# Top-8 attention of 4 sequences as one pipeline over 32 tiles, with its layer norm inside

**Profiler page.** The page is one execution under the profiler, slowest core; times in us unless marked ns, Lnnn a source line. Parts: engine busy times, 40 slices in busy tenths (PEclk is TensorE's granted clock), DMA queues, the critical chain, the costliest instruction groups (busy, mean ns, idle before and its releaser), DMA issues.

```text
span 4630.2 us, 166550 instructions
## 1 busy us (share of the span) xinstructions
PE 4285.4 (93%) x68635; PEld 2983.8 (64%) x68635; DVE 3690.3 (80%) x6994; ACT 3307.1 (71%) x9579; POOL 2155.5 (47%) x914
## 2 busy tenths in 40 slices
PE   5999997767999999999999999999999999999995
PEld 4888874444666666666566665666666666566663
DVE  5777776567999779897799977989779897698975
ACT  3666653336888668887688876888768887688872
POOL 0000001005666446664476644766447674466642
PEclk9999997998999999999999999999999999999997
DMA  1000000002322213232132321223212322132331
GB/s 58 1 2 1 2 8 12 0 2 59 80 75 76 71 43 79 72 80 71 43 78 73 80 71 43 76 75 77 74 41 75 78 75 76 38 76 71 78 82 49
DMA packets 222940, 257.47 MB, mean 56 GB/s; under 512 B 92550, under 2 KB 121248, under 8 KB 221024
## 3 DMA queue, kind: packets, MB, share of 16 engines
q1 hardware_dynamic: 218016, 244.64, 20.2%
q10 hardware_dynamic: 4160, 2.10, 0.2%
HBM read 27.59 MB, written 4.19 MB: 7 GB/s over the span
## 4 chain that ended last, share of the span: by engine, by line
PE 48%; POOL 14%; DVE 10%; issue 9%; ACT 2%; DMA 0%; POOLq 0%; ACTq 0%; DVEq 0%
PE ps L994 15%; PE ps L1089 6%; PE ps L1058 5%; PE ps L1100 5%; POOL arena L939 4%; POOL arena L934 4%; POOL arena L943 3%; PE ps L1032 3%; PE ps L1128 2%; PE ps L1118 2%; PE ps L1119 2%; PE ps L1068 2%; PE ps L1038 2%; DVE arena L1383 2%; DVE arena L1368 2%
## 5 line engine op out<-in xcount | busy, mean ns | idle before, releaser
L1250 ACT ACTIVATE arena<-ps,arena 128x64 f32<-128x64 f32 x3072 | 1197.4, 419 | 303.0 <-DVE arena L1397 302.9
L994 PE MATMUL ps<-Wqkv,XS 128*128 128x512 f32 x2320 | 1190.3, 624 | 22.3 <-ACT arena L1238 11.4
L947 POOL TENSOR_TENSOR arena<-arena 128x1024 f32<-128x1024 f32 x193 | 454.0, 2352 | 893.5 <-DVE arena L1368 893.5
L1250 ACT ACTIVATION_READ_ACCUMULATOR arena<-ps,arena 128x1 f32 x3072 | 674.6, 220 | 0.0
L939 POOL TENSOR_TENSOR arena<-arena,half 128x16 f32<-128x16 f32 x193 | 564.3, 2924 | 70.8 <-ACT arena L1250 33.8
L1089 PEld LDWEIGHTS ps<-arena 64*64 64x64 f32 x24576 | 399.6, 135 | 297.2 <-issue 296.1
L934 POOL TENSOR_TENSOR arena<-arena,half 128x16 f32<-128x16 f32 x194 | 562.6, 2900 | 29.9 <-DVE arena L1377 29.9
L994 PEld LDWEIGHTS ps<-Wqkv,XS 128*128 128x128 f32 x2320 | 377.6, 193 | 263.9 <-issue 221.8
L1374 DVE TENSOR_REDUCE floored<-arena 128x16 f32<-128x1024 f32 x387 | 469.6, 1213 | 43.8 <-ACT arena L1222 43.7
L943 POOL TENSOR_TENSOR arena<-arena 128x1024 f32<-128x1024 f32 x193 | 453.8, 2351 | 96.9 <-DVE arena L1368 96.9
L1222 ACT ACTIVATE arena<-ps 128x1024 f32<-128x1024 f32 x387 | 408.8, 1056 | 97.8 <-PE ps L994 97.5
(11 more groups left out here) (170 smaller groups left out, 7700.2 us busy)
## 6 DMA issues: line engine op xcount, KB each, us to landing
arena<-arena SPq DMA_DIRECT2D x1158, 128.0 KB
arena<-arena SPq DMA_DIRECT2D x770, 64.0 KB, 2.0
Wqkv<-in_L_ffn_Wqkv SPq DMA_DIRECT2D x7, 1536.0 KB, 6.0
XT<-X SPq DMA_DIRECT2D x48, 128.0 KB
XT<-X SPq DMA_DIRECT2D x48, 127.0 KB
Wo<-in_L_ffn_Wo SPq DMA_DIRECT2D x7, 512.0 KB, 4.0
W<-in_L_ffn_W SPq DMA_DIRECT2D x7, 341.0 KB
X<-in_L_attn_x SPq DMA_DIRECT2D x4, 512.0 KB, 6.1
```

Of the source, the lines that this page charges most:

```text
L947: nc.gpsimd.tensor_tensor(out=D_qk[:, 0, :], in0=D_t1[:, 0, :], in1=D_t2[:, 0, :], op=ALU.add).then_inc(d_q, 1)
L994: return nc.tensor.matmul(ps[:, 2 * j + c, :], XS[:, t * P:t * P + P], Wqkv[:, at], start=True, stop=True)
L1250: ins = nc.scalar.activation(D_p[:, 64 * at:64 * at + 64], ps[:, 6 + e, 64 * c:64 * c + 64], ACT.Exp, bias=D_bias[:, at:at + 1], scale=D_r ...
```

**Old kernel.**

| | us |
|---|---|
| median of 3 runs | 4625.67 (4622.23 to 4631.16) |
| the profiled execution | 4631.98 |
| its span in the profile | 4630.2 |
| top-8 stage, from the trace | 808.5 to 1031.5, 223.0 |
| layer norm `ln3` with its barriers, from the trace | 1031.5 to 1061.2, 29.7 |
| TensorE matmul busy, whole span | 4285.4 (93%) |
| VectorE busy, whole span | 3690.3 (80%) |
| ScalarE busy, whole span | 3307.1 (71%) |
| GpSimd busy, whole span | 2155.5 (47%) |

**Task.**

```python
sim = jnp.einsum('btd,bsd->bts', x, x) / math.sqrt(D)      # similarity of the tokens
causal = jnp.tril(jnp.ones((T, T), dtype=bool), k=-1)      # strictly earlier tokens
sim_m = jnp.where(causal[None], sim, neg)
vals, idx = jax.lax.top_k(sim_m, K)                        # 8 most similar earlier tokens
A = zeros.at[b, t, idx].max(valid)                         # adjacency
...
# softmax of (x W_q^T)(x W_k^T)^T / sqrt(32) over the kept tokens gives weights of x (the messages);
# the first token takes the mean of its sequence;
# out = x + scale * gelu(gain * (mix * x + (1 - mix) * messages) + bias); then a layer norm
```

**Patch.**

- The four loops over the sequences become straight-line code over 32 items, item i being tile i % 8 of sequence i // 8. The buffers for queries, keys, probabilities, turned probabilities, base term and the sum ahead of the GELU are doubled; `XT` is read in place.
- TensorE's two score products become two steps with a wait each: `similar` waits only for the selection of the tile before, `attend` for its masked maximum.
- The message of item i - 1 is issued behind the turned probabilities of item i.
- Projections and mean of the next sequence are issued at tiles 5 and 6 of this one.
- The base term moves from VectorE to GpSimd.
- Base addition, GELU, update and layer norm of a sequence are issued among tiles 0 to 4 of the next one; `ln3` and one barrier go. The norm is written into `X` in place, with no ScalarE copy. Some memsets on GpSimd move behind the last barrier, and the scaling of the rope tables ahead of the stage.

```diff
-            with pe.Fori(0, B) as b:
-                def scores(t):
-                    n = (t + 1) * P
-                    if t:
-                        pe.wait_ge(c_rep, TB * b + t)
-                        pe.wait_ge(c_sc, TB * b + t)
...
+            def similar(i):
+                if i:
+                    pe.wait_ge(c_rep, i)
+                b, t = i // TB, i % TB
+                scores(i, 0, XT[:, i * P:i * P + P], XT[:, b * N:b * N + N], c_sim)
+
+            def attend(i):
+                b, t = i // TB, i % TB
+                if i:
+                    pe.wait_ge(c_sc, i)
+                if t == 0:
+                    pe.wait_ge(c_q, b + 1)
+                    pe.wait_ge(c_k, b + 1)
+                scores(i, 2, C_q[0:DHEAD_C, b % 2, t * P:t * P + P], C_k[0:DHEAD_C, b % 2, :], c_score)
...
+            for i in range(ITEMS):
+                b, t = i // TB, i % TB
+                if i + 1 < ITEMS:
+                    similar(i + 1)
+                    attend(i + 1)
+                turn(i)
+                if i:
+                    message(i - 1)
+                if b and t == 4:
+                    turn_x(2 * b - 2)
+                    turn_x(2 * b - 1)
+                if b + 1 < B:
+                    if t == 5:
+                        project(b + 1, 0, c_q_ps)
+                    if t == 6:
+                        project(b + 1, 1, c_k_ps)
+                        mean(b + 1)
+            message(ITEMS - 1)
+            turn_x(2 * B - 2)
+            turn_x(2 * B - 1)
...
+            for i in range(ITEMS):
+                b, t = i // TB, i % TB
+                probabilities(i)
+                keep_turned(i)
+                if b and t == 1:
+                    activate(b - 1)
+                if b and t == 4:
+                    keep_x(2 * b - 2)
+                    keep_x(2 * b - 1)
+                if b + 1 < B:
+                    if t == 5:
+                        keep_queries(b + 1)
+                    if t == 6:
+                        keep_keys(b + 1)
...
-                steps.add(nc.vector.tensor_tensor(C_base, x, gm[:, None, 0, :].to_broadcast([P, TB, P]), ALU.mult))
                 steps.wait()
-                steps.add(nc.vector.tensor_tensor(C_base, C_base, rows[:, None, 1, :].to_broadcast([P, TB, P]), ALU.add))
...
+            select(0)
+            for i in range(ITEMS):
+                b, t = i // TB, i % TB
+                if i + 1 < ITEMS:
+                    select(i + 1)
+                if i:
+                    blend(i - 1)
+                if b and t == 0:
+                    add_base(b - 1)
+                if b and t == 1:
+                    update(b - 1)
+                if b and t == 2:
+                    centre(b - 1)
...
+            blend(ITEMS - 1)
+            add_base(B - 1)
+            update(B - 1)
+            centre(B - 1)
...
+        def c_pool(pool):
+            def base(b):
+                if b >= 2:
+                    pool.wait_ge(c_pre, b - 1)
+                to = C_base[:, b % 2, :, :]
+                nc.gpsimd.tensor_tensor(out=to, in0=X[:, b * TB:b * TB + TB, :], in1=gm[:, None, 0, :].to_broadcast([P, TB, P]), op=ALU.mult).then_inc(c_base, 1)
+                pool.wait_ge(c_base, 2 * b + 1)
+                nc.gpsimd.tensor_tensor(out=to, in0=to, in1=rows[:, None, 1, :].to_broadcast([P, TB, P]), op=ALU.add).then_inc(c_base, 1)
+
+            base(0)
+            base(1)
+            for b in range(B):
+                for g in (2 * b, 2 * b + 1):
+                    pool.wait_ge(c_var, g + 1)
+                    nc.gpsimd.tensor_tensor(out=rstd[:, g % 2, :], in0=ve[:, g % 2, :], in1=half[:, 0:GT], op=ALU.pow).then_inc(c_rstd, 1)
+                if b + 2 < B:
+                    base(b + 2)
...
-            nc.gpsimd.memset(D_kT[:, :, :, :], 0.0)
-            nc.gpsimd.memset(D_vw[:, 0, 0, :], 0.0)
-            nc.gpsimd.memset(E_own[:, 0:4 * GTOK], 1.0)
-            ln_pool(pool, "ln3")
...
             pool.wait_ge(s_wload, 48)
             scale_rope()
+            c_pool(pool)
             barrier(pool)
+            nc.gpsimd.memset(D_vw[:, 0, 0, :], 0.0).then_inc(d_zero, 1)
+            nc.gpsimd.memset(D_kT[:, :, :, :], 0.0)
+            nc.gpsimd.memset(E_own[:, 0:4 * GTOK], 1.0)
```

More of the change, by code:

```diff
@@ new lines, in build @@
+        C_p = carve(2 * N).rearrange("p (u k) -> p u k", u=2)
+        C_pT = carve(2 * N).rearrange("p (u t q) -> p u t q", u=2, t=TB)
+        C_base = carve(2 * N).rearrange("p (u t d) -> p u t d", u=2, t=TB)
+        C_pre = carve(2 * N).rearrange("p (u t d) -> p u t d", u=2, t=TB)
+        C_mean = carve(P)
+        C_top = carve(8)
+        C_max = carve(2 * TB)
+        C_nmax = carve(2 * TB)
+        C_rs = carve(2 * TB)
+        C_r = carve(2 * TB)
+        (c_q_ps, c_k_ps, c_q, c_k, c_sim, c_score, c_rep, c_sc, c_max, c_p, c_pT_ps, c_pT, c_msg, c_used, c_mean, c_pre, c_gelu, c_scaled,
+         c_base, c_x, c_var, c_rstd, c_xn, c_xT_ps, c_xs, c_zero) = (
+            sem("c_" + x) for x in ("q_ps", "k_ps", "q", "k", "sim", "score", "rep", "sc", "max", "p", "pT_ps", "pT", "msg", "used", "mean",
+                                    "pre", "gelu", "scaled", "base", "x", "var", "rstd", "xn", "xT_ps", "xs", "zero"))
@@ new lines, in build, with first_columns, project, scores @@
+        ITEMS = T
+        XM = XT[:, 0:COLS].rearrange("p (t d) -> p t d", t=T)
+        def first_columns(buf):
+            return buf[64:128, 0:COLS].rearrange("p (b n) -> p b n", n=N)[:, :, 0:1]
+        def c_tensor(pe):
+            def project(b, j, done):
+                if j == 0:
+                    if b:
+                        pe.wait_ge(c_pT, TB * b - 2)
+                else:
+                    pe.wait_ge(c_q, b + 1)
+                    if b:
+                        pe.wait_ge(c_pT, TB * b - 1)
+                for c in range(2):
+                    ins = nc.tensor.matmul(ps[0:DHEAD_C, 4 + c, :], wqkT[:, j, :], XT[:, b * N + c * 512:b * N + c * 512 + 512], start=True, stop=True)
+                ins.then_inc(done, 1)
+            def scores(i, lo, lhsT, rhs, done):
+                n = (i % TB + 1) * P
+                for c0 in range(0, n, 512):
+                    c1 = min(n, c0 + 512)
+                    nc.tensor.matmul(banks(lo, 2)[:, c0:c1], lhsT, rhs[:, c0:c1], start=True, stop=(c1 < n))
+                nc.tensor.matmul(banks(lo, 2)[:, n - P:n], identb[:, :], mask_causal[:, :], start=False, stop=True).then_inc(done, 1)
+            def similar(i):
[8 more added lines that the diff above has]
+                if t == 0:
+                    pe.wait_ge(c_q, b + 1)
+                    pe.wait_ge(c_k, b + 1)
+                scores(i, 2, C_q[0:DHEAD_C, b % 2, t * P:t * P + P], C_k[0:DHEAD_C, b % 2, :], c_score)
+            def turn(i):
+                b, t = i // TB, i % TB
+                pe.wait_ge(c_p, i + 1)
+                if i:
+                    pe.wait_ge(c_pT, i)
+                pe.wait_ge(c_k, b + 1 + (t == TB - 1 and b + 1 < B))
+                if t == TB - 2 and b + 1 < B:
+                    pe.wait_ge(c_q, b + 2)
+                for k in range(t + 1):
+                    ins = nc.tensor.transpose(banks(4, 2)[:, k * P:(k + 1) * P], C_p[:, i % 2, k * P:(k + 1) * P], ident[:, :])
+                ins.then_inc(c_pT_ps, 1)
+            def message(i):
+                b, t = i // TB, i % TB
+                pe.wait_ge(c_pT, i + 1)
+                if i:
+                    pe.wait_ge(c_used, i)
+                for k in range(t + 1):
+                    ins = nc.tensor.matmul(ps[:, 6, 0:P], C_pT[:, i % 2, k, :], X[:, b * TB + k, :], start=(k == 0), stop=(k == t))
+                ins.then_inc(c_msg, 1)
+            def mean(b):
+                if b:
+                    pe.wait_ge(c_used, TB * (b - 1) + 1)
+                if b > 1:
+                    pe.wait_ge(c_xs, 2 * (b - 1))
+                for k in range(TB):
+                    ins = nc.tensor.matmul(ps[:, 7, 0:P], first_mean[:, :], X[:, b * TB + k, :], start=(k == 0), stop=(k == TB - 1))
+                ins.then_inc(c_mean, 1)
+            def turn_x(g):
+                pe.wait_ge(c_xn, g + 1)
+                if g:
+                    pe.wait_ge(c_xs, g)
+                pe.wait_ge(c_used, TB * (g // 2) + 1 + (TB if g // 2 + 1 < B else 0))
+                for j in range(GT):
+                    ins = nc.tensor.transpose(ps[:, 7, j * P:(j + 1) * P], X[:, GT * g + j, :], ident[:, :])
+                ins.then_inc(c_xT_ps, 1)
+            similar(0)
+            project(0, 0, c_q_ps)
+            project(0, 1, c_k_ps)
+            mean(0)
+            attend(0)
+            for i in range(ITEMS):
[4 more added lines that the diff above has]
+                turn(i)
+                if i:
+                    message(i - 1)
[11 more added lines that the diff above has]
+            turn_x(2 * B - 1)
@@ L632, in c_scalar, with keep_queries, keep_keys @@
         def c_scalar(act):
```

(155 more changed lines are left out.)

66 lines of the change are left out of this document (11 added, 55 removed).

**Effect.** The edit saved 1.0% of the run time.

The changed kernel takes 4575.43 us (median of 4 runs, 4566.47 to 4578.65), the kernel before in the same series 4623.95 us. The ratio is 0.9899 with a 95% interval of 0.9886 to 0.9912: 1.0% faster, 48.5 us, with 41 to 53 us inside the interval. The predicted range, 4587 to 4613 us, lies above it.

The account below looks back on a forecast made before the run. The prediction held that no engine bounds the stages, only waiting in a ring. It summed 45 + 3 x 54 + 18 = 225 us in place of 253, with 2 us for GpSimd: 4600 us, 8 times in 10 between 4587 and 4613.

Parts of the forecast that it names:

- That no engine bounds the stage, and that waiting in a ring is what can be won: Where the change acts: a sequence takes about 56 us, TensorE busy 42, VectorE 33, ScalarE 19; the rest is waiting.
- most of the 72 us would come back: VectorE's waits over four sequences, 47.5 us for scores and 24.8 us for messages: most removed, not all.
- most of the layer norm leaves the path: Layer norm behind the sequences, 29.7 us until the deep layers: most removed; statistics and norm add VectorE about 5 us a sequence.
- its own next step: Tiles 0 to 3 of a sequence: VectorE has more to do than TensorE, also addition, update, statistics and norm; 24 us.
- running the sequences into each other is part of the gain: Across sequences: a later one takes about 54 us, against 63 with its norm share before; a tail stays behind the last tile.
- The sum: The two stages: 45 + 3 x 54 + 18 = 225 us in place of 253, so 28 us less.
- first sequence: First of the four sequences: lacks the norm work, about 45 us.
- second and third, each: Later sequences: about 54 us each, from 24 us for tiles 0 to 3 and about 30 us for 640 to 1024 columns.
- the last, up to its last exponential: Fourth sequence: given about 54 us like every later sequence.
- the tail behind: Behind the last tile: message, addition, GELU with table load, update, statistics, norm, transposes and copies, about 18 us.
- GpSimd slowing VectorE: In the pipeline: GpSimd's base term may slow VectorE, as in the last norm group; 2 us.
- The slower rival: ScalarE's GELU between exponentials stalls early tiles: 8 us more per sequence and in the tail, kernel 4638 us; slower 0.02.

**Why the prediction was wrong.**

The forecast was faster, by 26 us, in a range of 4587 to 4613 us; it came out faster by 48.5 us, of which the two stages show 41.9. The direction was right and the size missed.

**Main cause of the measured outcome.** The kernel is faster mainly because TensorE issues the message of a tile only after the turned probabilities of the next one, VectorE takes it up a tile later, and TensorE no longer stands for ScalarE's copy; that wait was 21.9 us in the kernel before and 23.3 us with the old order in the new kernel, and is gone in the changed one. With the message alone put back in its own tile, and all else of the change kept, the two stages (top-8 and layer norm) took 257.7 us against 213.7 changed and 255.6 before, and the kernel 4620.76 us, a ratio of 0.9992 (0.9979 to 1.0005) to before. In that arrangement the one order is worth 44 us: 21 us as plain waits, and 23 us through TensorE's granted clock (with small matmuls put into the wait, 22.8 us came back and the clock rose from 0.78 to 0.89 of 2.4 GHz).

How the 41.9 us divide depends on the arrangement. With the sequences one after the other, the norm at the end and the message in its own tile the stages took 235.8 us, 19.8 us less than before; the message a tile late took 20.8 us more off, to 215.0 us, at the same granted clock of 0.88; laying the sequences over each other with the norm inside took off the last 1.3 us. So the message's order is the largest single part, and the smaller changes named at the end of this section come next; with the message in its own tile and the sequences laid over each other nothing is left of their 19.8 us (257.7 us). The message's order alone, put into the kernel before, was not run.

**That no engine bounds the stage, and that waiting in a ring is what can be won: right.** VectorE's waits for scores and messages were 72 us and are 38 us, with one new wait of 10 us at the start, and a ring of waits was what the change opened. That most of the 72 us would come back was too much: about half did.

**That most of the layer norm leaves the path: wrong.** With the norm taken out of the pipeline and put behind the last tile the stages took 217.9 us against 213.7, so hiding it is worth 4 us and not most of its 29.7: without it inside, the tail behind the last selection grew by 16 us and the sequences became shorter by 12. It stands at tiles 1 and 2, where VectorE is the longer engine, and there it lengthens the pipeline. The prediction saw this in its own next step (24 us for tiles 0 to 3; measured 23.5) and still counted the norm as removed.

**That running the sequences into each other is part of the gain: not borne out in the stages.** With the sequences one after the other and the norm at the end the stages took 215.0 us, within 1.3 us of the full change. In that form the second and third sequence take 47.3 and 43.0 us; with the ends laid over the next one they take 47.5 and 47.6 us, and with the norm inside as well 50.7 and 50.9. That is read from one trace of each form. By the timed medians the one-after-the-other form is 11.3 us slower than the full change (4586.74 against 4575.43 us), so part of the gain may lie there; the deep layers behind, whose code is the same, differ by 11.9 us in the two traces, and which it is stays open.

**The sum: three terms mis-sized, and one end of the interval.** The prediction had 225 us for the new stages, against 253 before, and 2 us more for GpSimd.

| term | predicted | measured |
|---|---|---|
| the stages before | 253 | 255.6 |
| first sequence | 45 | 47.3, its first 1.0 us before the first selection among it |
| second and third, each | 54 | 50.7 and 51.0 |
| the last, up to its last exponential | 54 | 45.3 |
| the tail behind | 18 | 19.5 |
| sum of the new stages | 225, and 2 for GpSimd | 213.7 |

The step that failed is the one that gave all three later sequences 54 us. The last one took 45.3 us and makes 8.7 of the 16 us by which the saving was too small. It has no successor, so no projections and no mean for one, and no base term runs on GpSimd beside it: its step from tile 6 to tile 7 takes 5.4 us instead of 7.4, and that from tile 3 to tile 4 takes 5.6 instead of 7.7. For the other two, tiles 4 to 7 were put at 30 us and took 27.2 us. The stage before began at 805.5 and not at 808.5 us: VectorE's base term and the copy of `XT` ahead of the first projections had been left out of it, which makes 2.6 us.

**GpSimd slowing VectorE: right in kind, about twice the size.** It was put at 2 us. The masking on 128 x 512 took 2.07 us in place of 0.43 us beside GpSimd's base term. Timeline of the kernel after:

```profile
868.61 2.34 POOL L858 TENSOR_TENSOR arena<-X,gm 128x1024 f32<-128x1024 f32 x1
869.16 2.07 DVE L762 TENSOR_SCALAR arena<-arena 128x512 f32<-128x512 f32 x1
...
825.78 0.43 DVE L762 TENSOR_SCALAR arena<-arena 128x512 f32<-128x512 f32 x1
```

The last row is the same operation in the first sequence, with GpSimd idle. Four such tiles took 1.25 us on average, so (1.25 - 0.43) x 4 = 3.3 us, and one of 256 columns 1.16 us in place of 0.29: 4.2 us together, of VectorE's time. In the first row GpSimd had begun 0.55 us earlier and ended at 870.95 us; VectorE's short operation ended 0.28 us after that. The Trainium skill, page "SBUF — State Buffer", section "Who interferes with whom", says that a tensor_scalar in a two-port mode and a GpSimd operation share one pair of ports, and that the later one is blocked until the earlier ends. By that rule, the trace agrees.

**The slower rival, the GELU between two exponentials with its table loads: it happens, and is small.** At tile 2 of a sequence TensorE stood 1.29 us for an exponential that had waited behind two table loads of 1.28 us and the GELU. It was priced at 8 us a sequence.

**What the prediction did not have at all is the clock.** Nothing in its sum depends on it, and the miss hardly comes from it: TensorE is at half clock for about 66 us of the stages before and 64 us of the changed ones. In the changed kernel it falls once in each of the later sequences:

```profile
861.00:865.20 4.20, 2.91 (x11) 1.24 (x12) 3.78 (x13) 3.52 (x6) 0.00 (x0) 0.99 0.01 2
865.20:878.80 13.60, 9.76 (x26) 5.71 (x25) 12.55 (x41) 1.85 (x4) 6.74 (x4) 0.50 0.13 39
878.80:902.40 23.60, 22.29 (x113) 13.04 (x112) 14.16 (x30) 10.85 (x17) 0.00 (x0) 1.00 0.00 1
```

These are busy times by stretch of the kernel after (PE, PEld, DVE, ACT and POOL busy, then PEclk). TensorE works 2.91 of 4.20 us, with a stand of 1.29 us in it; then the clock falls to 1.2 GHz and stays there for 13.6 us, the first 4 of which TensorE mostly stands, 3.3 us of them for VectorE, which has the update and the statistics ahead of its next selection. What it would gain without that was not run.

**What stays open.** Between the kernel before (255.6 us) and the form with sequences one after the other and the message in its own tile (235.8 us) lie 19.8 us. They belong to the transpose read in place, to the split wait, the base term on GpSimd, the projections ahead of the GELU's end and the layer norm without its barrier and copy together; they were not taken apart. The two traces put 4.9 of the 19.8 us behind the last selection and most of the rest between tile 7 and the next tile 1, 19.5 to 21.2 us against 24.6 to 26.9. There TensorE's projections stood 19.8 us in the kernel before, four times, for ScalarE's copy of the transpose behind a table load, and 6.1 us in the later form, which reads the transpose in place; that this wait is what came back is likely and not shown.

**What to carry to other kernels.**

When a ring of engines waits on itself, try first to issue the last link of an item behind the first of the next one; here that order was worth 21 to 44 us in the traces, and laying the sequences over each other with the norm inside 1.3 us (11 us by the timed medians). Work that is moved between the tiles is free only where the engine that does it has time at that place: count the busy time of each engine over those tiles, not over the stage. A wait of TensorE may have to be priced twice, by its length and by the clock behind it: here the same waits cost 21 us in one arrangement and 44 in the other. And the last item of a pipeline lacks the work for a successor, so it is shorter than the others.

**What the runs showed of the hardware.**

More work made the kernel faster: with 288 small bf16 matmuls put into TensorE's waits, in the form with the message in its own tile, the two stages went from 257.7 to 234.9 us, while the granted clock rose from 0.78 to 0.89 of 2.4 GHz; TensorE's waits for the copy had been 23.3 us in 32 pieces of at most 1.1 us. So in that form filling the short waits for the copy raised the clock. Such waits don't lower it everywhere: with the sequences one after the other, 22.8 us of them in 31 pieces stood beside a granted clock of 0.88, and in the kernel before 21.9 us in 28 pieces beside 0.87. What else the interleaved order adds to them was not taken apart. The Trainium skill, page "TensorE: Matmul & The Clock Gate", section "Part 1: The HAM clock gate", says that the array's clock is either half or full and is set by how busy TensorE has recently been; by that rule, the traces agree, with stretches at 0.50 and at 1.00 in the same sequence.
